# Layer norm of the second chunk moved into the attention heads of the first, and a new order of the last output quarter

## The edit

The body of the layer norm loop becomes a function `emit_ln_tile`. The first chunk calls it for its eight tiles as before; the second chunk's tiles are emitted in the first chunk, one after each of the heads 16 to 23. For that, all q projection groups that remain are emitted at once when the first chunk comes to head 15. From then on the list `qpend` is empty, and the heads use four score banks (`use4`). In the last quarter of an output slab the loops are exchanged: token tile by token tile, its eight Wo matmuls and four `b_view` matmuls, then its eviction, in place of all 64 Wo matmuls and then pairs of tiles.

```diff
+    def emit_ln_tile(tok0_, t):
+        (the loop body below, unchanged)
+        return last_dv
...
-        for t in range(NT):
-            row0 = tok0 + t * 128
...
-        dv_xnT_done = p.cur("dv")
+        if c == 0:
+            for t in range(NT):
+                emit_ln_tile(tok0, t)
+            dv_xnT_done = p.cur("dv")
+        else:
+            dv_xnT_done = ln1_dv[0]
...
                     p.release(("xstage_dv", 0), "ac", p.cur("ac"))
+                    if c == 0:
+                        while qpend:
+                            kind_, sp_, fn_ = qpend.pop(0)
+                            fn_()
+                        p.release(("xnT_w",), "pe", qproj_last_pe[0])
+                        p.release(("xnstage",), "pe", p.cur("pe"))
...
                     if g2 == 0:
                         qpop(1)
+                if c == 0 and 16 <= h <= 23:
+                    ln1_dv[0] = emit_ln_tile(CH, h - 16)
                 continue
...
-                for k8 in range(8):
-                    for t in range(NT):
+                for t in range(NT):
+                    sl = t % 3
+                    for k8 in range(8):
                         p.op("tensor", ... QC[:, kk, tile t], wo_slab[ss][:, k8_, :] ...)
-                for t0p in range(0, NT, 2):
-                    pe_fp = {}
+                    pe_f = None
                     for n in range(4):
-                        for t in (t0p, t0p + 1):
-                            pe_fp[t] = p.op("tensor", ... zgT[:, nn, tile t], b_view[pp][:, nn, :] ...)
-                    for t in (t0p, t0p + 1):
-                        (wait, add to x, store, next load of x)
+                        pe_f = p.op("tensor", ... zgT[:, nn, tile t], b_view[pp][:, nn, :] ...)
+                    (wait, add to x, store, next load of x)
```

More of the change, by code:

```diff
@@ L192, in build_program @@
                     inc="dgp", incby=16)
+    def emit_ln_tile(tok0_, t):
+        row0 = tok0_ + t * 128
+        xsl = 0
+        v_xstage = v_xstage2[xsl]
+        p.need("sync", ("xstage", xsl))
+        p.need("sync", ("xstage_dv", xsl))
+        v = p.op("sync", lambda E, r=row0, xs=v_xstage: E.dma_start(
+            out=xs, in_=dx[r:r + 128, :]), inc="dsx", incby=16)
+        p.wait("vector", "dsx", v)
+        dv_red = p.op("vector", lambda E, xs=v_xstage: E.reduce_sum(
+            c_nsum, xs, axis=AX.X, negate=True), inc="dv")
+        p.release(("xstage_dv", xsl), "dv", dv_red)
+        p.wait("scalar", "dsx", v)
+        p.need("scalar", ("xnstage",))
+        ac_sq = p.op("scalar", lambda E, xs=v_xstage: E.activation(
+            v_xnstage, xs, AF.Square, accum_out=c_sumsq), inc="ac")
+        p.wait("vector", "dv", dv_red)
+        dv_msq = p.op("vector", lambda E: E.scalar_tensor_tensor(
+            c_msq, c_nsum, 1.0 / (float(D) * float(D)), c_nsum, ALU.mult, ALU.mult),
+            inc="dv")
+        p.wait("vector", "ac", ac_sq)
+        p.wait("vector", "dv", dv_msq)
+        dv_var = p.op("vector", lambda E: E.scalar_tensor_tensor(
+            c_var, c_sumsq, 1.0 / float(D), c_msq, ALU.mult, ALU.subtract), inc="dv")
+        p.wait("scalar", "dv", dv_var)
+        p.wait("scalar", "dv", dv_eps)
+        ac_ln = p.op("scalar", lambda E: E.activation(c_t1, c_var, AF.Ln, bias=c_eps),
+                     inc="ac")
+        p.wait("scalar", "ac", ac_ln)
+        ac_rstd = p.op("scalar", lambda E: E.activation(c_rstd, c_t1, AF.Exp, scale=-0.5),
+                       inc="ac")
+        p.wait("vector", "ac", ac_rstd)
+        dv_lb = p.op("vector", lambda E: E.scalar_tensor_tensor(
+            c_lbias, c_nsum, 1.0 / float(D), c_rstd, ALU.mult, ALU.mult), inc="dv")
+        p.wait("scalar", "dv", dv_lb)
+        ac_apply = p.op("scalar", lambda E, xs=v_xstage: E.activation(
+            v_xnstage, xs, AF.Identity, bias=c_lbias, scale=c_rstd), inc="ac")
+        p.release(("xstage", xsl), "ac", ac_apply)
+        p.wait("tensor", "dgp", ld_ident)
+        p.wait("tensor", "ac", ac_apply)
+        last_pe = None
+        last_dv = None
+        for kb in range(8):
+            bank = kb % 2
+            p.need("tensor", ("ps_t", bank))
+            pe_tr = None
+            for j in range(4):
+                k = kb * 4 + j
+                pe_tr = p.op("tensor", lambda E, b=bank, jj=j, kk=k: E.transpose(
+                    ps_t[b][:, jj * 128:(jj + 1) * 128],
+                    v_xnstage[:, kk * 128:(kk + 1) * 128], ident[:]), inc="pe")
+            p.wait("vector", "pe", pe_tr)
+            p.need("vector", ("xnT_w",))
+            last_dv = p.op("vector", lambda E, b=bank, kb_=kb, tt=t: E.tensor_copy(
+                xnT[:, kb_ * 4:kb_ * 4 + 4, tt * 128:(tt + 1) * 128],
+                ps_t[b][:, 0:512].rearrange("p (a b) -> p a b", b=128)), inc="dv")
+            p.release(("ps_t", bank), "dv", last_dv)
+            last_pe = pe_tr
+        p.release(("xnstage",), "pe", last_pe)
+        return last_dv
@@ L194, in build_program @@
+    ln1_dv = [None]
     for c in range(2):
@@ new lines, in build_program @@
+                        pe_f = p.op("tensor", lambda E, b=fbanks[t][2], nn=n, pp=par,
+                                    tt=t: E.matmul(
+                            b[:], zgT[:, nn, tt * 128:(tt + 1) * 128], b_view[pp][:, nn, :],
+                            start=False, stop=(nn == 3)),
+                            inc="pe" if n == 3 else None)
+                    pe_fin_last = pe_f
+                    p.wait("vector", "pe", pe_f)
+                    p.wait("vector", "dsr%d" % sl, xrd_ds[t])
@@ new lines, in build_program @@
+                    p.need("vector", ("ost", t % 2))
+                    dv_o = p.op("vector", lambda E, b=fbanks[t][2], ss=sl, so=t % 2:
+                                E.tensor_add(
+                        v_ost[so], b[:], v_xrd[ss]), inc="dv")
+                    p.release(fbanks[t][:2], "dv", dv_o)
+                    p.release(("xrd", sl), "dv", dv_o)
+                    p.wait("scalar", "dv", dv_o)
+                    do_v = p.op("scalar", lambda E, r=tok0 + t * 128, so=t % 2, ff=fsp:
+                                E.dma_start(
+                        out=dout[r:r + 128, ff * 512:(ff + 1) * 512], in_=v_ost[so]),
+                        inc="do%d" % (t % 2), incby=16)
@@ L895, in build_program @@
+                    p.release(("ost", t % 2), "do%d" % (t % 2), do_v)
+                    if t + 3 < NT:
+                        issue_xrd(t + 3)
                 p.release(("astream", sl2), "pe", pe_fin_last)
```

## The program it belongs to

```python
xn  = layernorm(x)                       # x: 8 x 2048 x 4096
q   = xn @ Wq                            # 32 heads of 128
k,v = split(xn @ Wkv)                    # one shared k and v head
att = softmax(q k^T * scale + slope_h * (pos_k - pos_q), causal) v
s   = (xn @ Wq_w^T) @ keys^T             # 64 experts, top 16, softmax -> gate
z   = (xn @ A_w^T) * gate                # 512 wide
out = x + att @ Wo + 2 * (z @ B_w^T)
```

## Where the time went without the edit

| what | value |
|---|---|
| time, median of 2 runs | 5556.81 us (5553.83 to 5559.78) |
| profiled execution, its own time | 5500.4 us |
| its span, slowest core (all cores 5449.8 to 5498.8) | 5498.8 us |
| TensorE busy | 3617.6 us, 66% |
| VectorE busy | 1286.9 us, 23% |
| ScalarE busy | 1184.8 us, 22% |
| granted TensorE clock over the span | 0.80 |
| chain that ended last | PE 56%, DVE 14%, DMA 13%, ACT 10%, issue 6% |

### One profiled run, no edit

The page is one execution under the profiler, slowest core; times in us unless marked ns, Lnnn a source line. Parts: engine busy times, 40 slices in busy tenths (PEclk is TensorE's granted clock), DMA queues, the critical chain, the costliest instruction groups (busy, mean ns, idle before and its releaser), DMA issues.

```text
span 5498.8 us, 42735 instructions; the slowest of 8 cores (5449.8 to 5498.8 us)
## 1 busy us (share of the span) xinstructions
PE 3617.6 (66%) x15108; PEld 1486.0 (27%) x15108; DVE 1286.9 (23%) x2247; ACT 1184.8 (22%) x1884; POOL 167.5 (3%) x175
## 2 busy tenths in 40 slices
PE   1576566665656677873476666666677777677887
PEld 1332222321111133331232222333212121133333
DVE  4211111224444300003311112222333333300000
ACT  4002222322121100002202323334333333300000
POOL 0000000000000000000000000000000000000000
PEclk9887777777777789986688777767788888888877
DMA  4342322121110255554352222112010010055543
GB/s 116 62 70 47 55 47 47 40 45 16 16 16 0 44 113 113 107 111 117 78 76 48 47 41 46 34 24 45 8 16 4 12 16 0 0 109 114 107 102 89
DMA packets 288491, 302.10 MB, mean 55 GB/s; under 512 B 28192, under 2 KB 249376, under 8 KB 282400
## 3 DMA queue, kind: packets, MB, share of 16 engines
q0 software_dynamic: 244800, 165.26, 21.7%
q1 hardware_dynamic: 25056, 100.54, 5.6%
q10 hardware_dynamic: 18432, 33.56, 1.6%
HBM read 429.53 MB, written 33.55 MB: 84 GB/s over the span
## 4 chain that ended last, share of the span: by engine, by line
PE 56%; DVE 14%; DMA 13%; ACT 10%; issue 6%; DVEq 0%; ACTq 0%; POOL 0%; SPq 0%; POOLq 0%
PE ps_a L438 19%; DMA out<-scratch 5%; DMA wstream<-wq 4%; DVE scratch L610 4%; PE ps_c L559 4%; ACT astream L758 4%; PE ps_t L564 4%; PE ps_a L853 3%; PE ps_c L853 3%; PE ps_s L853 3%; PE ps_s L577 3%; PE ps_t L853 3%; PE ps_c L702 2%; DMA scratch<-x 2%; ACT astream L596 2%
## 5 line engine op out<-in xcount | busy, mean ns | idle before, releaser
L438 PE MATMUL ps_a<-xnT,wstream 128*128 128x512 bf16 x4096 | 1102.6, 436 | 101.9 <-DMA wstream<-wq 101.7
L596 ACT ACTIVATE astream<-ps_s,scratch 128x512 bf16<-128x512 f32 x628 | 424.5, 687 | 1052.1 <-PE ps_s L577 775.8
L438 PEld LDWEIGHTS ps_a<-xnT,wstream 128*128 128x128 bf16 x4096 | 447.4, 110 | 733.7 <-issue 387.6
L702 PE MATMUL ps_c<-scratch,vT 128*128 128x256 bf16 x735 | 210.3, 386 | 496.7 <-DVE scratch L677 196.8
L758 ACT ACTIVATE astream<-scratch,cols 128x128 bf16<-128x128 f32 (+10 forms) x240 | 207.0, 862 | 1215.7 <-DVE scratch L748 1213.9
L559 PE MATMUL ps_c<-astream,vT 128*128 128x512 bf16 x680 | 284.8, 419 | 197.5 <-ACT astream L596 187.8
L853 PE MATMUL ps_a<-astream,QC 128*128 128x512 bf16 x768 | 244.2, 402 | 256.2 <-DVE scratch L883 226.4
L449 DVE TENSOR_SCALAR QC<-ps_a 128x512 bf16<-128x512 f32 x128 | 88.5, 692 | 1260.5 <-PE ps_a L438 1086.7
L587 DVE TENSOR_TENSOR ps_s<-ps_s,scratch 128x512 f32<-128x512 f32 x252 | 174.3, 698 | 513.6 <-PE ps_s L577 507.2
L564 PE MATMUL ps_t<-astream,onescol 128*1 128x512 bf16 x680 | 279.1, 410 | 0.0
L577 PE MATMUL ps_s<-QC,kT 128*128 128x512 bf16 x628 | 264.2, 441 | 0.0
(11 more groups left out here) (108 smaller groups left out, 3105.3 us busy)
## 6 DMA issues: line engine op xcount, KB each, us to landing
wstream<-wq POOLq DMA_DIRECT2D x64, 1024.0 KB, 14.6
astream<-wo POOLq DMA_DIRECT2D x64, 1024.0 KB, 9.1
scratch<-x SPq DMA_DIRECT2D x16, 2048.0 KB, 8.8
scratch<-x SPq DMA_DIRECT2D x128, 256.0 KB, 4.7
out<-scratch ACTq DMA_DIRECT2D x128, 256.0 KB, 4.8
scratch<-ab SPq DMA_DIRECT2D x30, 1088.0 KB, 5.1
astream<-awt POOLq DMA_DIRECT2D x16, 1024.0 KB, 11.0
wstream<-bwt POOLq DMA_DIRECT2D x16, 512.0 KB, 11.4
```

What stands on the lines that cost most here:

```text
L438: E.matmul(ps_a[b][:], wq_half_view[hh][:, kk % 16, mm * 128:(mm + 1) * 128], xnT[:, kk, t2 * 512:(t2 + 1) * 512], start=(kk == 0), stop=( ...
L596: ii=idx: E.activation(astream[:, ss * 1024:ss * 1024 + 512], b[:, 0:512], AF.Exp, bias=v_bc[:, hh, ii:ii + 1]), inc="ac")
L702: E.matmul(ps_c[b][:, 0:256], vT[:, jj * 128:(jj + 1) * 128], u[:, c0:c0 + 256], start=st, stop=fin), inc="pe")
```

## Expected

TensorE was taken to set the pace, idling after nearly every output slab for evictions paced by two buffers and stores. Terms -230 - 20 + 40 - 20 + 35 = -195, 25 returned: 5557 - 170 = 5387 us, range 5290 to 5480.

## On the chip

Faster: a run takes 3.1% less time than it did.

The change made the kernel faster: 5361.33 us (median of 11 runs, 5297.35 to 5484.57) against 5537.99 us (median of 10, 5473.24 to 5657.04), ratio 0.9687 with a 95% interval of 0.9607 to 0.9766. In some executions the cores of one die, four of the eight, run at a lower granted clock and take longer: the ratios and the median spans of a die leave these executions, or these dies, out. The profiled execution took 5296.49 us, its span 5294.9 us, against 5498.8 us before.

The account below looks back on a forecast made before the run.

Parts of the forecast that it names:

- clock term: Output stage: unbroken matmuls may be granted less clock, as the last slab had 0.80, not 0.97; 25 us given back.
- the rest: Outside the output stage: norm -20 us, weight loads at the head 15 drain +40, warm groups -20, heads without projections +35.
- The output stage was put at -230 us: Output slabs of both chunks: stores run under matmuls, 1.5 us of wait left per slab, 16 x 14.5 = about 230 us gained.
- The norm: Second chunk's layer norm: its 146 us stretch goes, 132 us return in heads 16 to 23, 20 us booked as gained.
- Draining 15 projection groups: At head 15 of chunk 0: three exposed weight loads of about 13 us each, +40 us; warm groups give 20 back.
- The heads without projections: Heads 16 to 29 of chunk 0 lose the projections that kept the clock up, +35 us by estimate.
- The rival built on it: Output stage of both chunks at 0.80 clock (175 us), heads and norm 80 us over, near 5620 us; chance of slower 0.04.

## Review

### Why the prediction was right

The time was predicted at 5387 us, 170 below before, and came out at 5361.33 us; the ratio 0.9687 is 3.1% off, as forecast. The main cause of the outcome is the output stage: its evictions were paced by DMA round trips through two store buffers (and three x buffers), bunched behind each slab's matmuls, and TensorE waited 16.2 us for the last of them. Exchanging the loops alone, with the layer norm left in its place, took the median span of a die from 5462.4 to 5270.2 us; keeping the old loops and giving the evictions eight buffers of each kind gave a ratio of 0.9543. The moved norm gained nothing: alone, with the projections drained for it, it gave 1.0009 (0.9960 to 1.0058).

The mechanism was right. That the total came so near is in part luck: the output stage with its clock term was put at -230 + 25 = -205 us and gave 192; the rest was put at +35 us and cost 11.5 us with the old output loops put back, 17 us on top of the new ones. The two errors offset each other, so that -170 met -175 us (5462.4 to 5287.1).

- **The output stage was put at -230 us, as 16 slabs that keep 1.5 us each of the wait. The cause was right, the size too large.** The loop order alone measured 192 us. The mis-sized term is the rest of the wait: 64.2 / 14 = 4.6 us a slab, not 1.5. I had noted that a tile now comes every 2.6 us, and did not set it against the buffers: two cover 2 x 2.6 = 5.2 us, and a store took 5.7 us to land behind an addition of 0.7 us. So evictions fall behind by about (6.4 - 5.2) / 2 = 0.6 us a tile, an estimate from these durations, some 4 us over the six or seven tiles that follow. I had also named only the two output buffers: with eight of them and the old order, the three x buffers alone still kept TensorE waiting 12.3 us a slab, and only with eight of both did the wait fall to 1.5 us.
- **The norm was to lose its 146 us stretch and come back as 8 x 16.5 = 132 us. Right in the mechanism** (146 - 132 is 14 us; 20 were booked). Heads 16 to 23 took 47.6 us each (seven intervals between the reduces, 1426.71 to 1759.82), heads 24 to 31 32.3 us each: 15.3 us a tile, 122 us, for a stretch of 147 us. A tile's chain from reduce to transposes was as long between heads (9.9 us) as alone (10.0): it was emitted between two heads, and TensorE was idle for 11.4 us while the tile went through VectorE and ScalarE. Only the load was hidden.
- **Draining 15 projection groups (32 matmuls each) was put at +40 us of weight loads and -20 us of warmer matmuls. About right.** The wait for weights grew by 33 us, from 101.7 to 135.1. The drain took 145.6 us (1217.3 to 1362.9), 9.7 us a group with these waits, against a mean of 9.1 us inside the heads before: about +9 us in place of +20, so the matmuls gave back some 24. The granted clock was 0.88 in this stretch.
- **The heads without projections were put at +35 us. Right.** They took 32.3 us (eight heads, 1774.4 to 2032.5); before, a head with a group took 39.1 us (14 intervals between the groups, 1229.1 to 1777.1), less its group 30.0. That is 2.3 us for 15 heads, 34 us. The granted clock was 0.64 there, against 0.75 over the heads with groups before; no run separates the clock from the four score banks that these heads also use. Drain, heads and norm make 9 + 34 + 122 = 165 us, and the heads 15 to 31 grew by 163.4 us.
- **Unbroken matmuls were to lose clock, 25 us. They did not.** TensorE was busy for 513.2 us in the first output stage before and after; the stage's granted clock rose from 0.90 to 0.97 as the waits went, and the matmuls between them had been at 0.97 already. The last slabs of before, on which I had based the term, ran at 0.81 on the profiled core and its neighbour, but at 0.90 to 0.91 on the other six cores in the same stretch (5146 to 5440 us), two of them on the same die, so this was not a property of the stage; why the two cores fell stays open. The rival built on it, the output stage at 0.80 throughout, did not come about: both stages ran at 0.97.

The page Perfetto Trace Analysis of the Trainium skill (Identifying Performance Opportunities, Optimization Strategy) says that the same gap repeated on the engine that should be saturated can mean too few buffers for the next tile. The trace and the runs agree: a gap of 16.2 us at each slab's end, 12.3 us with eight store buffers, 1.5 us with eight x buffers as well. More buffers were not the only cure: the exchanged loops kept two and left 4.6 us.

### What to carry to other kernels

A gap that repeats at the end of each block is first to be read for what paces the last consumer: here evictions waited for buffers that stores and loads gave back, and spreading them under the block's matmuls (4.6 us left of 16.2) or giving them buffers (1.5 us left) removed most of the wait. Before booking a residue for such a spread, set the interval between tiles times the number of buffers against a buffer's round trip. Work that is emitted between two blocks of an in-order program is not overlapped by that: here the whole chain of a norm tile came along (9.9 us from reduce to transposes, 10.0 in its own stretch), and only the load ahead of it was hidden.

### What the runs showed of the hardware that was not expected

- DMAs took longer to land as they moved under the matmuls: stores 5.7 us in place of 4.8, the 256 KB x loads 6.9 in place of 4.7, the Wo rows 11.8 in place of 9.1 (medians of the profiles before and after; with the exchanged loops alone 5.7, 6.7 and 11.2), while the DMA share of the first output stage rose from 0.55 to 0.65.
- Even a wait of only 4 us was followed by matmuls at the lower clock. The timeline of TensorE after such a wait, in the complete change (a stretch like it stands after each of the seven slab waits of this stage, 3.8 to 5.7 us):

```profile
2115.36 0.66 PE L870 MATMUL ps_a<-astream,QC 128*128 128x512 bf16 x2 [4.04 <-DVE scratch L896]
2115.80 1.06 PE L870 MATMUL ps_c<-astream,QC 128*128 128x512 bf16 x2
2116.66 1.06 PE L870 MATMUL ps_s<-astream,QC 128*128 128x512 bf16 x2
2117.51 1.06 PE L870 MATMUL ps_t<-astream,QC 128*128 128x512 bf16 x2
2118.36 1.00 PE L870 MATMUL ps_a<-astream,QC 128*128 128x512 bf16 x2
2119.20 0.60 PE L870 MATMUL ps_c<-astream,QC 128*128 128x512 bf16 x2
2119.63 0.59 PE L870 MATMUL ps_s<-astream,QC 128*128 128x512 bf16 x2
```

  The first pair still runs at 0.22 us a matmul (2115.36 to 2115.80), the next eight at 0.43, and from 2119.20 on they run at 0.22 again: 8 x 0.21 = 1.7 us on top of the wait. These are the clock's two levels, 2.4 and 1.2 GHz (512 columns in 0.213 and 0.427 us).
- Giving the stores eight buffers gave 68 us, giving stores and x loads eight each 228 us (5462.4 to 5233.9 us, median spans): with a pair of limits of nearly the same pace, the first remedy shows little of what lies behind.
